# Expert products and key maxima trade even and odd steps of the attention loop

## The edit

Up products, tanh and the turn of the next four token tiles move from even to odd steps (30, 32, ... 124 become 31, 33, ... 125). Down products and centring move from odd to even (33, ... 127 become 34, ... 128), and the hidden values from odd to even. The eight windows of a group move to even steps. The number and size of all operations stay.

```diff
-TILE_STEP = 30
+TILE_STEP = 31
 TILE_EVERY = 2
 UP_AT = {TILE_STEP + TILE_EVERY * s: s for s in range(LOOP_TILES)}
 DOWN_AT = {u + TILE_EVERY + 1: s for u, s in UP_AT.items()}
 TURN_AT = {TILE_STEP + TILE_EVERY * (TB * m - 1): m for m in range(LOOP_TILES // TB)}
-WINDOW_AT = {u: w for w, u in enumerate((17, 19, 21, 23, 25, 26, 29, 31))}
+WINDOW_AT = {u: w for w, u in enumerate((16, 18, 20, 22, 24, 28, 30, 32))}
 SHIFT_STEP = 33
```

## What the kernel has to compute

```python
xn = _layernorm(x)
s = attention(xn)                      # softmax(q k^T + bias + causal) v, then Wo
# experts: top 2 of 16, for each chosen expert e
h = silu(xn @ W1.T) * (xn @ W3.T)      # 256 wide: the "up" products
y = h @ W2.T                           # back to 128: the "down" product
yn = (y - mu) / sqrt(var + 1e-5) * gm + bt
g = silu(sum of coeff * yn)
out = x + s * g
```

## Baseline

| | |
|---|---|
| median of 3 runs | 455.58 us (451.6 to 457.14) |
| profiled execution | 455.59 us, span 453.7 us |
| TensorE matmul busy | 411.8 us, 91% of the span |
| ScalarE busy | 317.7 us, 70% |
| VectorE busy | 282.8 us, 62% |
| GpSimd busy | 113.1 us, 25% |
| mean granted TensorE clock | 0.971 |

### One profiled run, no edit

How to read it: one execution, slowest core, us unless ns; L and a number is a source line. 1 busy time by engine, 2 the same in 40 slices (tenths; PEclk the granted TensorE clock), 3 DMA queues, 4 the chain that set the end, 5 groups by cost and what they waited for, 6 DMA issues and landing times.

```text
span 453.7 us, 8412 instructions
## 1 busy us (share of the span) xinstructions
PE 411.8 (91%) x2855; PEld 177.4 (39%) x2858; DVE 282.8 (62%) x947; ACT 317.7 (70%) x432; POOL 113.1 (25%) x185
## 2 busy tenths in 40 slices
PE   8779797989999999999999999999999988988983
PEld 3323331223455454545544545454454521121322
DVE  4766665444638686765738776766756866467523
ACT  2869654877776777676776867776777778688770
POOL 4220067760011111110111111111111247771000
PEclk9989998999999999999999999999999999699995
DMA  5465279751144964433344884342443001110011
GB/s 153 122 245 190 72 208 283 211 205 46 46 138 156 266 197 138 139 113 109 126 134 152 232 223 161 106 145 88 135 144 110 21 25 52 50 51 19 23 48 30
DMA packets 38501, 58.00 MB, mean 128 GB/s; under 512 B 5362, under 2 KB 28338, under 8 KB 38450
## 3 DMA queue, kind: packets, MB, share of 16 engines
q1 hardware_dynamic: 35488, 52.94, 38.2%
q0 software_dynamic: 2112, 4.21, 3.2%
q10 hardware_dynamic: 852, 0.24, 0.3%
HBM read 43.66 MB, written 13.66 MB: 126 GB/s over the span
## 4 chain that ended last, share of the span: by engine, by line
PE 63%; ACT 15%; DVE 13%; issue 4%; POOL 2%; DMA 2%; DVEq 0%; ACTq 0%; POOLq 0%
PE ps L483 22%; PE ps L496 21%; ACT work L716 13%; PE ps L535 9%; DVE ps L870 4%; PE ps L545 3%; PE ps L469 1%; DVE row_max L811 1%; PE ps L525 1%; PE ps L576 1%; PE ps L516 1%; POOL xnT L1397 1%; PE ps L445 1%; DVE o_sb L845 1%; PE ps L563 1%
## 5 line engine op out<-in xcount | busy, mean ns | idle before, releaser
L716 ACT ACTIVATE work<-ps 128x1024 f32<-128x1024 f32 (+3 forms) x320 | 271.8, 895 | 107.9 <-DVE ps L870 71.5
L496 PE MATMUL ps<-aug 73*128 73x512 bf16 (+3 forms) x640 | 158.4, 357 | 18.4 <-ACT work L716 16.4
L483 PE MATMUL ps<-work,v_aug 128*9 128x512 f32 (+3 forms) x1280 | 151.0, 544 | 0.4 <-ACT work L716 0.4
L870 DVE TENSOR_TENSOR ps<-ps,bias_pm 128x256 f32<-128x256 f32 (+1 forms) x304 | 95.0, 376 | 35.3 <-PE ps L496 34.8
L496 PEld LDWEIGHTS ps<-aug 73*128 73x128 bf16 x640 | 43.7, 98 | 184.1 <-ACT work L716 148.9
L1249 POOL TENSOR_SCALAR y_eps<-y_mv 128x1 f32<-128x1 f32 x48 | 10.7, 223 | 218.7 <-DVE y_mv L888 218.7
L535 PE MATMUL ps<-work 128*128 128x128 f32 x384 | 51.0, 276 | 0.0
L535 PEld LDWEIGHTS ps<-work 128*128 128x128 f32 x384 | 48.4, 192 | 4.0 <-issue 1.0
L1387 POOL DMA_INDIRECT slots_in<-xn,slot_i x32 | 32.0, 1000 | 29.9 <-DVE slot_i L1053 20.5
L876 DVE SCALAR_TENSOR_TENSOR work<-work,ps 128x256 f32<-128x256 f32 x48 | 20.0, 417 | 28.4 <-ACT work L785 28.4
L483 PEld LDWEIGHTS ps<-work,v_aug 128*9 128x9 f32 x1280 | 19.0, 88 | 33.1 <-issue 15.5
(11 more groups left out here) (131 smaller groups left out, 291.0 us busy)
## 6 DMA issues: line engine op xcount, KB each, us to landing
work<-in_experts SPq DMA_DIRECT2D x48, 512.0 KB, 3.5
aug<-parts_dram SPq DMA_DIRECT2D x32, 288.0 KB
slots_in<-bias_pm SPq DMA_DIRECT2D x4, 768.0 KB, 7.3
work<-slots_in SPq DMA_DIRECT2D x12, 256.0 KB, 2.9
slots_out<-work SPq DMA_DIRECT2D x48, 64.0 KB, 1.7
parts_dram<-work SPq DMA_DIRECT2D x12, 192.0 KB
bias_pm<-bias_dram SPq DMA_DIRECT2D x4, 512.0 KB, 6.5
x_sb<-in_x SPq DMA_DIRECT2D x4, 256.0 KB, 4.7
```

What stands on the lines that cost most here:

```text
L483: last = nc.tensor.matmul(out_ps[h * COLS:h * COLS + VW, col:CH], v[:, j, h, :], prob[buf][:, h, 0:n], start=(u in FIRST_STEP), stop=(u in ...
L496: nc.tensor.matmul(pair_ps[pair][:, i, 0:n], aug[b][0:ROWS, 1, j // QC, h, j % QC * P:(j % QC + 1) * P], aug[b][0:ROWS, 0, c, h, CH - n:CH ...
L716: nc.scalar.activation(prob[buf][:, 2 * pair:2 * pair + 2, 0:n], pair_ps[pair][:, :, 0:n], ACT.Exp).then_inc(s["probs_ready"], 1)
L870: nc.vector.tensor_tensor(view, view, bias_pm[:, bass.ds(head + h, 1), first:first + n].rearrange("p h n -> p (h n)"), ALU.add).then_inc(s ...
```

## Timing with the edit

The kernel now needs 2.3% more time.

The changed kernel took 463.76 us (median of 4 runs, 463.07 to 465.02), against 455.45 us for the kernel before in the same comparison. The ratio is 1.0229, with a 95% interval of 1.0182 to 1.0276: slower by about 10 us at the ratio, 8.3 us by the medians. It is slower clear of the noise; whether by more or less than 2%, the interval leaves open. The profiled execution took 463.07 us, with a span of 461.2 us against 453.7.

What follows compares the result with a forecast made beforehand. The prediction took TensorE to set the pace in the long middle stage, busy 194.66 of 200 us. From 455.6 us it took 1 us off there and added 2.4 us for the tail: 457.0 us, range 452 to 463 us.

Steps and rivals of the forecast that it cites:

- I see a mild gain there ... I take 1 us off: Middle stage, 120 to 320 us: moving work between neighbouring steps wins part of TensorE's 5.3 us idle remainder, taken as 1 us.
- have the whole odd step to finish: Middle stage: centring and maxima now fall behind the even step's bias additions, on which exponentials wait, with the odd step free.
- The suspect: Even steps: VectorE might fall behind, holding bias, hidden, maximum and centring, about 3.8 us of work in one step.
- The tail: Last tile: scaling behind step 129's bias additions ends 2.6 us later, delaying store, gathers and first mix; 2.4 us counted.

## Afterwards

### Why the prediction was wrong

Forecast was 457.0 us (452 to 463) with a gain of 1 us in the middle stage and a loss of 2.4 us in the tail. Measured were 463.76 us, against 455.45 us for the kernel before, just above the range.

- **The main cause, missed: the wait ahead of the shift.** At step 33 of a group TensorE turns (transposes) the negated row maxima for the next group. Before, that negation had in its step only the hidden values ahead of it in VectorE's list, and TensorE waited 0.30 us. With the change the last window (a maximum over scores) and the centring of step 32 and the scaling of step 33 stand ahead of it, and the scaling waits 0.81 us for a power that GpSimd computes. TensorE sits idle for 2.08 us in the second and in the third group, and the clock fell to half behind it. The two steps lose 3.22 and 3.16 us in the trace, 6.4 us, where the whole spans differ by 7.5. With the negation alone put ahead of the centring the changed kernel took 458.65 us and its ratio to the kernel before fell from 1.0229 to 1.0089, 6.4 us (5.1 us by the medians); its trace is 3.4 us shorter from step 33 to the end of each of the two groups, 6.8 us in all. The first group is spared (a wait of 0.42 us), as its first down product comes only at step 34. With only the windows moved and the tile operations left in place this wait did not appear, and with only the tile operations moved it was 1.67 us.
- **The step that failed** is "I see a mild gain there ... I take 1 us off". It weighed even against odd steps in general, and held that the centring and the maxima "have the whole odd step to finish". That is true of every step in which nothing on TensorE needs VectorE, but step 33 is odd and does; the step number that the change did not touch was the one to look at. From the end of step 39 to that of step 119 the changed kernel lost 7.30 us (217.82 against 210.52) instead of gaining 1.
- **No general gain showed either.** With the negation put ahead and the last down product put back the kernel took 452.66 us against 453.85, a ratio of 0.9994 [0.9960, 1.0028]; that interval does not exclude a gain of 1 us, but in its trace the 40 steps from one step 33 to the next take the same time as before (lead of 2.31 and 2.33 us at their ends). The windows no longer hold up the turn of the outputs at step 26 (0.88 us in the first group, 1.12 us in the next two), and new short waits of 0.28 to 0.45 us for exponentials in the first 14 steps of a group take about as much.
- **The suspect was right, the form wrong.** The prediction named VectorE's load in even steps (bias, hidden, maximum, centring) as the way to an error, as a matter of sum. What cost was the order: what stands ahead of one short instruction that TensorE waits for.
- **The tail was right in its mechanism and short in its size.** The prediction let the last tile's scaling fall behind the bias additions of step 129 and counted 2.4 us for it. It did fall there, the gathers and the first mix followed, and no slack took it up: VectorE's wait at the mix rose from 0.89 to 4.03 us and TensorE's from 1.34 to 4.42 us, 3.08 us lost in one step. Against the steps around it the scaling came 2.5 us later, as counted; the other 0.6 us are the last store, which took 2.12 us from issue to landing instead of 1.50. In all three kernels with the late last tile it took 2.1 to 2.2 us and in the other four 1.5; why stays open. With the last down product alone put back to step 127 the kernel took 459.15 us and the ratio fell from 1.0229 to 1.0125, 4.7 us; of that the trace gives 2.0 us to the moved work, as 0.75 us came back as a wait of the down product itself, and the rest mostly to half-clock stretches that came or did not.
- **No term for the clock.** The sum treated TensorE's idle time as its own price. Behind the two waits at the shift the granted clock was 0.59 and 0.66. Where the same 2.09 us wait was followed by full clock, step 33 to the end of the group took 16.96 us, and where by half clock 18.50 us: 1.5 us more. Behind the wait at the mix it was 0.53, but there the kernel before had 0.51 as well, so that stretch is no part of the loss.

The chain in short: VectorE works its list in order, so a short instruction inherits every wait ahead of it. The Trainium skill, PSUM — Partial Sum Buffer, section Engine vs sequencer instructions, says that "ScalarE/VectorE/GpSimdE queues are strict FIFO"; the trace agrees, with the negation at 222.94 us directly behind a scaling that it does not depend on.

### What to carry to other kernels

When work is shifted by a step, list the places that do not move (here the shift at step 33 and the gathers behind the last tile) and ask at each what now stands ahead of it in every engine's list. A 0.2 us instruction that TensorE waits for belongs directly behind its inputs, ahead of anything that waits for a third engine. And move what shares a bank together: windows, shift and turns all use one PSUM bank, and either half of this change alone made its own waits there (ratios 1.0406 with only the tile operations moved and 1.0078 with only the windows moved).

### What the runs showed of the hardware

- An idle stretch of TensorE of the same length is sometimes followed by half clock and sometimes not. Behind 2.09 us of waiting the granted clock stayed at 1.00 in one group and fell to the lower level (1.2 GHz of 2.4) in the next group of the same execution. Over all traces half clock followed four of six waits of 1.67 to 2.09 us for the negated maxima at step 33, and none of fifteen of 0.42 us or less. Behind the wait of 1.34 us at the mix the kernel before shows 0.51 from 386 to 393 us, while the changed kernel with the negation put ahead and the last down product put back has the same 1.34 us wait and full clock. First the kernel before, then that one, busy time by stretch (window, length, PE, PEld, DVE, ACT, POOL busy, clock, DMA share, GB/s):

```profile
386.00:393.00 7.00, 7.00 (x25) 1.18 (x26) 2.09 (x5) 3.39 (x4) 5.17 (x7) 0.51 0.18 47
```

```profile
386.00:393.00 7.00, 6.34 (x42) 1.28 (x46) 3.19 (x10) 5.55 (x8) 5.17 (x7) 1.00 0.19 47
```

- That difference alone moved the end by 2.85 us in these two traces (steps 136 to 139 take 9.03 and 6.18 us), which is about half of the spread of the runs of the kernel before (451.3 to 457.2 us). The Trainium skill, TensorE: Matmul & The Clock Gate, section What's actually happening, calls the number of slow matmuls that it measures at a kernel's start "run-variable"; in this case's traces the falls of the clock vary in the middle and at the end of a kernel too.
